# Post-norm transformer block on one Trainium2 core: two heads on the halves of TensorE's rows

## The chip, the core and the metric

The kernel runs on one core of a Trainium2 chip. Its engines are TensorE (PE, with its weight loads shown apart as PEld), VectorE (DVE), ScalarE (ACT), GpSimd (POOL) and SyncE (SP, which only issues DMAs here). The metric is device time of one execution in microseconds (us), the median of several runs.

## What is computed

One block for 16 sequences of 512 tokens and 128 channels: attention with 16 heads of width 8 (causal mask, a linear position bias, softmax), a residual and a layer norm, then a mixture of experts with two of eight experts for each token and one shared expert, again with a residual and a layer norm.

```python
q = (x @ q_w + q_b).reshape(Bx, Tx, NH, HD).transpose(0, 2, 1, 3)
kv = (x @ kv_w + kv_b).reshape(Bx, Tx, 2, NH, HD).transpose(2, 0, 3, 1, 4)
k, v = (kv[0], kv[1])
att = jnp.einsum('bhqd,bhkd->bhqk', q, k) * (1.0 / np.sqrt(HD))
att = att + build_alibi_bias(NH, Tx)[None]
att = jnp.where(causal[None, None], att, -jnp.inf)
att = jax.nn.softmax(att, axis=-1)
y = jnp.einsum('bhqk,bhkd->bhqd', att, v)
y = y.transpose(0, 2, 1, 3).reshape(Bx, Tx, Cx)
return y @ o_w + o_b
...
x = _layernorm(x + _L0_attn_ref(...))
x = _layernorm(x + _L0_ffn_ref(...))
```

## The kernel before

`attention` works through 16 sequences and keeps the normalized result and the router's logits in SBUF; `experts` then does the rest. The change touches `attention` alone.

**Scores in bf16.** q and k are each cut into three bf16 parts (high, rest, rest of the rest) whose nine products make a float32 product. One head's q and k stand in *stacks*: 128 rows (contraction), of which 72 hold the nine part products of width 8, 4 the position bias, 3 the negated row maximum (rows 96 to 98) and the others parts of the causal mask in steps of 16 tokens. The parts are written to DRAM by `store_parts` and read back, repeated, by `load_stack` (lines 286 to 301, SP's queue), a quarter of the heads at a time; the stacks are double buffered by sequence.

**Two passes over the scores.** For the row maxima, `max_bank` (lines 426 and 428) multiplies rows 0 to 95 of a head's stacks into a PSUM bank `maxed` (4 banks), and adds a causal mask to each diagonal block of 128 by a product of an identity with `causal`; DVE takes the maximum of a bank with one instruction (line 700). There are 40 banks for each sequence. The maxima go through a transposition (`m`, line 353), a split into three parts, and a DMA into rows 96 to 98 of the q stack (line 333). Then `unit` (line 444) makes the scores, transposed, less their maxima, into one of 2 banks `scores`; ACT takes the exponential of a bank (line 528), POOL zeroes what lies above the diagonal (line 566), and `weighted` (line 460) multiplies by the values, four heads at once, each in 32 of TensorE's columns, into the bank `pv`. A column of ones in `vaug` gives the softmax's sums. There are 40 units for each sequence, 10 for each quad of heads.

**Jobs.** Everything else of a sequence shares one PSUM bank, `misc`: transposing x (`xt`), projections `q`, `k`, `v` (lines 366, 369), the transposed and normalized y (`y0` to `y3`, `yn`), output projection `o` (line 389), layer norm `ln` (DVE, line 686), the transposed result `x1t` and the logits `lg` (line 398).

**What sets the order.** Step n works on several sequences at once: units of sequence n, row maxima of n+1 (30 banks) and n+2 (10 banks), jobs of n-1 to n+2. `plan(g)` gives for quad g one list of units, pv pieces, max banks and jobs, and every engine walks through that list in the same order, each item waiting on semaphores. A unit waits for the exponential of the unit two before it; a max bank for the DVE's maximum of the bank four before it.

**Layer norm.** After `o`, DVE adds the residual into `x_tiles` (674), takes bn_stats and bn_aggr (678, 682), POOL makes the reciprocal root (575, 578), DVE normalizes in place (686, four instructions); POOL copies the result away (582) and PE transposes it for the router.

Of the kernel before, what the change touches and what calls it, by code (L numbers as in the profile page):

```python
# [7 lines left out]
BF16 = mybir.dt.bfloat16  # L8
F32R = mybir.dt.float32r
I32 = mybir.dt.int32  # L10
U16 = mybir.dt.uint16
# [16 lines left out]
PROD = PARTS * PARTS * HD  # L28
PARTS_STORED = 16 * (1 + PARTS)
BIAS_ROWS = 4  # L30
CUT = 16
MAX_ROW = 96
STACK_ROWS = 128
# [10 lines left out]

def stack_constants():
# [4 lines left out]
    q = np.zeros((STACK_ROWS - PROD, NH, T), np.float32)  # L50
    k = np.zeros((STACK_ROWS - PROD, NH, T), np.float32)
# [4 lines left out]
    k[MAX_ROW - PROD:MAX_ROW - PROD + PARTS] = 1  # L56

    free = [*range(PROD + BIAS_ROWS, MAX_ROW), *range(MAX_ROW + PARTS, STACK_ROWS)]
    block = np.arange(T) // CUT
    for r, row in zip(range(T // CUT - 1), free, strict=False):  # L60
        q[row - PROD] = block == r
        k[row - PROD] = np.where(block > r, NEG, 0)
    assert len(free) >= T // CUT - 1
    return bf16_bits(q), bf16_bits(k)


def causal_constant():

    mask = np.triu(np.full((P, P), NEG, np.float32), 1)
    return bf16_bits(mask)  # L70
# [30 lines left out]


def segment(hh, kt):

    if kt == 0:
        return hh, 0, T
    if kt == 2:
        return 2 * QUAD + hh // 2, hh % 2 * 2 * P, 2 * P
    return QUAD + hh, 0 if kt == 1 else 3 * P, T - kt * P
# [7 lines left out]

MAX_AT = (10, 20, 30, 0)
# [3 lines left out]
def plan(g):  # L122

    score = "unit0 unit1 pv0 unit2 unit3 unit4 pv1 unit5 unit6 pv2 unit7 pv3 unit8 unit9".split()
    maxes = [f"max{MAX_AT[g] + n}" for n in range(10)]
    jobs = list(JOBS[g])
    keyed = []
    for rank, items in enumerate((score, jobs, maxes)):
        lead = 0.5 if rank < 2 else 0.05
        keyed += [((n + lead) / len(items), rank, n, x) for n, x in enumerate(items)]  # L130
    if g == 3:
        early = {"m": 0.08, "mr": 0.25}
        keyed = [(early.get(x, a), r, n, x) for a, r, n, x in keyed]
    return [x for *_, x in sorted(keyed)]

# [38 lines left out]
def attention(nc, io, dram, keep):  # L174

    with ExitStack() as ctx:
# [12 lines left out]
        causal = sb("causal", [P, P], BF16)  # L189
# [3 lines left out]
        wk = sb("wk", [P, C])  # L193
# [4 lines left out]
        vb = sb("vb", [P, C])  # L198
# [5 lines left out]
        qstack = [sb(f"qstack{n}", [P, NH, T], BF16) for n in range(2)]  # L204
        kstack = [sb(f"kstack{n}", [P, NH, T], BF16) for n in range(2)]
# [5 lines left out]
        wq_in = rest[0][:, 0:C]  # L211
# [15 lines left out]
        minus_half = sb("minus_half", [P, QT])  # L227
        eps = sb("eps", [P, QT])
        x1_tiles = sb("x1_tiles", [P, QT, C])
# [1120 lines left out]
```

## Time and profile before

| | |
|---|---|
| median of 3 runs | 1355.2 us (1354.33 to 1355.21) |
| the profiled execution | 1357.47 us, of which the span in the trace is 1355.4 us |
| attention | to about 795 us of the span; the experts after that |
| PE busy over the span | 87% |
| DVE, ACT, POOL busy | 63%, 57%, 45% |

The trace is one execution. "Busy" of PE is the union of its matmuls with modelled ends; what a matmul costs in a stream is read from the distance of the starts. An entry in square brackets is idle time of the engine before the row, and what ended it.

### The profile page before, as it was taken

The numbers are of one execution on the slowest core, as the hardware profiler recorded it, in microseconds if no ns is written. First come the engines' busy times: TensorE is split into PE (matmuls) and PEld (weight loads), VectorE is DVE, ScalarE is ACT, GpSimd is POOL, SyncE is SP. The second block draws the span as 40 slices with busy tenths as digits, with TensorE's granted clock in tenths as the row PEclk, the third lists the DMA queues.
The fourth block names the chain that finished last, engine by engine and source line by source line (L and its number), as shares of the span: only waits on it lengthen the run. The fifth ranks groups of instructions, "written<-read, shape, count | busy, mean of one in ns | idle before, by whom it ended". The sixth has DMA issues, their size and how long they took to land. (4 is left out here: it accounts for less than half of the span.)

```text
span 1355.4 us, 30224 instructions
## 1 busy us (share of the span) xinstructions
PE 1181.2 (87%) x9378; PEld 848.4 (63%) x9444; DVE 854.1 (63%) x2155; ACT 775.2 (57%) x1659; POOL 606.4 (45%) x1064
## 2 busy tenths in 40 slices
PE   2789999999999999999998738969999899998974
PEld 1445455545554555455554327959999799997864
DVE  3887778777877787878774254453333255563775
ACT  1166666666666666666666504556666566665442
POOL 0044434443444344444444406777600145551687
PEclk9799999999999999999999858999999999998998
DMA  6655343434443434344331043213322233332232
GB/s 154 146 120 112 81 103 91 110 80 103 96 109 76 107 96 108 74 107 99 96 89 28 9 108 114 82 65 99 108 60 58 61 85 105 104 105 72 72 85 73
DMA packets 144008, 123.63 MB, mean 91 GB/s; under 512 B 21625, under 2 KB 130361, under 8 KB 143674
## 3 DMA queue, kind: packets, MB, share of 16 engines
q1 hardware_dynamic: 128350, 99.14, 29.4%
q0 software_dynamic: 8192, 16.79, 4.3%
q10 hardware_dynamic: 7356, 6.29, 1.9%
q8 instruction: 62, 1.02, 0.3%
q14 instruction: 48, 0.39, 0.1%
HBM read 73.14 MB, written 44.04 MB: 86 GB/s over the span
## 5 line engine op out<-in xcount | busy, mean ns | idle before, releaser
L528 ACT ACTIVATE probs<-scores 128x512 f32<-128x512 f32 x640 | 363.8, 594 | 181.8 <-PE scores L444 176.3
L566 POOL TENSOR_SCALAR_AFFINE_SELECT probs<-probs 128x256 f32<-128x256 f32 (+1 forms) x640 | 237.6, 378 | 373.6 <-ACT probs L528 366.6
L426 PE MATMUL maxed<-kstack,qstack 96*128 96x512 bf16 (+3 forms) x1024 | 272.7, 308 | 25.8 <-DMA kstack<-k_parts 21.3
L992 DVE TENSOR_TENSOR e_hid<-e_gate,e_up_ps 128x352 f32<-128x352 f32 x208 | 108.2, 520 | 216.8 <-ACT e_gate L1250 188.4
L444 PE MATMUL scores<-qstack,kstack 128*128 128x384 bf16 (+3 forms) x960 | 213.9, 295 | 16.7 <-ACT probs L528 13.4
L700 DVE TENSOR_REDUCE maxA<-maxed 128x4 f32<-128x512 f32 x256 | 175.3, 685 | 72.2 <-PE maxed L428 71.7
L428 PE MATMUL maxed<-causal,identb 128*128 128x128 bf16 x1024 | 195.8, 223 | 0.0
L426 PEld LDWEIGHTS maxed<-kstack,qstack 96*128 96x128 bf16 x1024 | 101.2, 99 | 150.3 <-issue 60.0
L460 PE MATMUL pv<-probs,vaug 128*32 128x512 f32 (+3 forms) x2048 | 191.1, 446 | 0.1
L1173 PE MATMUL e_gate_ps<-e_w_in,e_xT 128*128 (+1 forms) x624 | 160.8, 367 | 23.7 <-DVE e_xT L997 22.7
L700 DVE TENSOR_REDUCE maxB<-maxed 128x4 f32<-128x512 f32 x256 | 174.1, 680 | 4.5 <-PE maxed L428 4.5
L1250 ACT ACTIVATE e_gate<-e_gate_ps 128x352 f32<-128x352 f32 x208 | 96.7, 465 | 121.1 <-PE e_gate_ps L1173 120.9
L444 PEld LDWEIGHTS scores<-qstack,kstack 128*128 128x128 bf16 x1024 | 83.2, 99 | 102.3 <-ACT probs L528 62.8
L1173 PE MATMUL e_up_ps<-e_w_in,e_xT 128*128 (+1 forms) x624 | 139.0, 332 | 0.0
L1173 PEld LDWEIGHTS e_gate_ps<-e_w_in,e_xT 128*128 128x128 f32 x624 | 99.8, 195 | 40.1 <-DVE e_xT L997 24.5
L1291 POOL DMA_INDIRECT e_raw_down<-y_sorted,e_place_best x64 | 62.8, 982 | 127.2 <-DMA y_sorted<-e_raw_down 115.3
L428 PEld LDWEIGHTS maxed<-causal,identb 128*128 128x128 bf16 x1024 | 102.5, 100 | 18.3 <-issue 9.9
L1173 PEld LDWEIGHTS e_up_ps<-e_w_in,e_xT 128*128 128x128 f32 x624 | 110.6, 197 | 0.0
L1191 PE MATMUL e_h_ps<-e_ident,e_hid 128*128 128x128 f32 x624 | 104.5, 277 | 0.7 <-DVE e_hid L992 0.7
L700 DVE TENSOR_REDUCE maxC<-maxed 128x4 f32<-128x512 f32 x128 | 87.2, 681 | 9.9 <-PE maxed L428 9.9
L1202 PE MATMUL e_y_ps<-e_w_down,e_running 128*128 (+3 forms) x624 | 87.0, 275 | 3.3 <-DVE e_total L1003 2.2
L1202 PE MATMUL e_y_ps<-e_w_down,e_counts 128*128 (+3 forms) x624 | 86.9, 275 | 0.0
(159 smaller groups left out, 1718.4 us busy)
## 6 DMA issues: line engine op xcount, KB each, us to landing
qstack<-q_parts SPq DMA_DIRECT2D x64, 288.0 KB
kstack<-k_parts SPq DMA_DIRECT2D x192, 96.0 KB
x_sorted<-zeros SPq DMA_DIRECT2D x32, 288.0 KB, 4.4
e_xs<-x_sorted SPq DMA_DIRECT2D x144, 64.0 KB
y_sorted<-e_raw_down SPq DMA_DIRECT2D x144, 64.0 KB, 1.9
q_parts<-parts SPq DMA_DIRECT2D x16, 384.0 KB
k_parts<-parts SPq DMA_DIRECT2D x48, 128.0 KB
xin<-in_x SPq DMA_DIRECT2D x16, 256.0 KB, 5.3
```

The lines of the kernel that those rows point to most:

```text
L426: pe.matmul(bank[:, col:col + (i + 1) * P], q[0:MAX_ROW, h, i * P:(i + 1) * P], ks[0:MAX_ROW, h, 0:(i + 1) * P], start=True, stop=False)
L428: last = pe.matmul(bank[:, col + i * P:col + (i + 1) * P], identb[:], causal[:], start=False, stop=True)
L444: last = pe.matmul(scores[n % SB][:, col:col + width], kstack[st.par(0)][:, h, kt * P:(kt + 1) * P], qstack[st.par(0)][:, h, kt * P:T], st ...
L460: last = pe.matmul(pv[hh * VW:(hh + 1) * VW, kt * P:T], vaug[st.par(off)][:, kt, g * QUAD + hh, :], probs[g % 2][:, at * T + col:at * T + ...
L528: act.activation(probs[g % 2][:, u * T:(u + 1) * T], scores[(UNITS * g + u) % SB][:], ACT.Exp).then_inc(S["exp_done"], 1)
L566: pool.affine_select(out=view, in_=view, compare_op=ALU.is_ge, fill=0.0, base=0, pattern=pattern, channel_multiplier=-1).then_inc(S["maske ...
L700: dve.tensor_reduce(out.rearrange("p a b -> p (a b)"), maxed[n % MB][:].rearrange("p (j t) -> p j t", t=P), AX.X, ALU.max).then_inc(S["max ...
L992: dve.tensor_tensor(hid[k][:, 0:F], gate[k][:], up_ps[k][:, 0:F], ALU.mult).then_inc(S["hid_done"], 1)
L1173: last = pe.matmul(bank[:, 0:F], xT[k][:, x_part, :], w_in[:, e, w, w_part, :].rearrange("p a f -> p (a f)"), start=n == 0, stop=n == 2)
L1191: last = pe.transpose(h_ps[:, j * P:(j + 1) * P], hid[k][:, j * P:(j + 1) * P], ident[:])
L1202: last = pe.matmul(y_ps[:, 0:C], hT[k][0:fw, j * P:(j + 1) * P], w_down[0:fw, e, j, :].rearrange("p a c -> p (a c)"), start=j == 0, stop=j ...
L1250: act.activation(gate[k][:], gate_ps[k][:, 0:F], ACT.Silu).then_inc(S["silu_done"], 1)
```

## The change

- Stacks of 64 rows for each head in place of 128: six part products (48 rows) in place of nine, 4 rows of position bias, 3 of maxima, 7 of causal mask in steps of 64 tokens. A head of even number lies in partitions 0 to 63, one of odd number in 64 to 127, and its matmuls are given that half of TensorE's rows.
- The list puts unit and max bank side by side, always `unit u, max u`, where the max bank is of a head in the other half. The causal mask of a bank is one product of all 128 rows over the last 128, 256 or 384 columns, in place of one or two of 128.
- The stacks are filled from the parts by 24 DMAs in SBUF, without DRAM, and there are three of them. The q and k weights are reordered on the host's side of the launch, which saves two copies at the start.
- The values are copied to `vaug` by ACT without their bias; the bias is added as ACT copies the normalized, transposed y. The layer norm's last step is four ACT instructions that write the kept result directly, with a shift that POOL makes (two small instructions more); POOL's copy is gone.
- `m` and `mr` move from after unit 0 and unit 2 of quad 3 to after max 1 and max 3.

```diff
-PROD = PARTS * PARTS * HD
+ROW_TILES, ROWS, SLOTS = 2, 64, 8
+Q_PARTS = (0, 1, 2, 0, 1, 0)
+K_PARTS = (0, 0, 0, 1, 1, 2)
+PROD = len(Q_PARTS) * HD
-CUT = 16
-MAX_ROW = 96
+MAX_ROW = PROD + BIAS_ROWS
+CUT = 64
+STACKS = 3
...
+def max_blocks(n):
+    quad, m = divmod(n, 10)
+    if m < QUAD:
+        return [(quad * QUAD + (m ^ 1), 3, 0)]
+    if m < 2 * QUAD:
+        h = quad * QUAD + (m - QUAD ^ 1)
+        return [(h, 2, 0), (h, 0, 3 * P)]
+    h = quad * QUAD + (m + 1) % 2
+    return [(h, 1, 0), (h + 2, 1, 2 * P)]
...
+        if x.startswith("unit"):
+            keyed += [(units / 10, 2, x), (units / 10, 3, f"max{MAX_AT[g] + units}")]
...
+    early = {"m": 0.2, "mr": 0.35} if g == 3 else {}
...
-                def store_parts(st):
...
+                def load_stack(st):
+                    buffer, done = st.stack(2), stack_loaded[st.stack(2)]
...
+                                        sp.dma_start(stack[row:row + HD, :, :],
+                                                     parts[tile * HD * SLOTS:(tile + 1) * HD * SLOTS, w, part, :]) \
+                                            .then_inc(done, 16)
...
-                        pe.matmul(bank[:, col:col + (i + 1) * P], q[0:MAX_ROW, h, i * P:(i + 1) * P],
-                                  ks[0:MAX_ROW, h, 0:(i + 1) * P], start=True, stop=False)
-                        last = pe.matmul(bank[:, col + i * P:col + (i + 1) * P], identb[:], causal[:],
-                                         start=False, stop=True)
+                        rows, slot = rows_of(h, MAX_ROW)
+                        pe.matmul(bank[:, col:col + (i + 1) * P], q[rows, slot, i * P:(i + 1) * P],
+                                  ks[rows, slot, 0:(i + 1) * P], start=True, stop=False, skip_group_check=True)
+                    at, mask = ((3 * P, slice(0, P)), (2 * P, slice(0, 2 * P)), (P, slice(P, T)))[n % 10 // QUAD]
+                    pe.matmul(bank[:, at:T], identb[:], causal[:, mask], start=False, stop=True,
...
+                                rows, slot = rows_of(g * QUAD + hh, ROWS)
                                 last = pe.matmul(scores[n % SB][:, col:col + width],
-                                                 kstack[st.par(0)][:, h, kt * P:(kt + 1) * P],
-                                                 qstack[st.par(0)][:, h, kt * P:T], start=True, stop=True)
+                                                 ks[rows, slot, kt * P:(kt + 1) * P],
+                                                 q[rows, slot, kt * P:T], start=True, stop=True)
...
+                    elif name == "v":
+                        copy(vaug[st.par(1)][:, :, :, 0:HD], misc[:].rearrange("p (i h d) -> p i h d", i=QT, d=HD), "v_ready")
...
+                        act.activation(ynT[:], misc[:], ACT.Identity, bias=vb[:, 0:1]).then_inc(S["ynT_ready"], 1)
+                    elif name == "ln":
...
+                            act.activation(keep["x1"][:, (st.number - 1) * QT + i, :], z[:, i, :], ACT.Identity,
+                                           bias=shift[:, i:i + 1], scale=rstd[:, i:i + 1]).then_inc(S["x1_done"], 1)
...
+                                pool.tensor_tensor(shift[:], minus_mean[:], rstd[:], ALU.mult).then_inc(S["shift_ready"], 1)
```

**PE, quad 0 of a step in the steady state.** `scores` are units, `maxed` from the stacks a max bank, `maxed<-causal,identb` its mask, `pv` the weighted sum, `xin` the transposition of x. Before:

```order
L426 MATMUL maxed<-kstack,qstack 128x512
L428 MATMUL maxed<-causal,identb 128x128
L444 MATMUL scores<-qstack,kstack 128x512
L353 MATMUL misc<-ident,xin 128x128 x4
L426 MATMUL maxed<-kstack,qstack 128x384
L428 MATMUL maxed<-causal,identb 128x128
L426 MATMUL maxed<-kstack,qstack 128x128
L428 MATMUL maxed<-causal,identb 128x128
L444 MATMUL scores<-qstack,kstack 128x512
L460 MATMUL pv<-probs,vaug 32x512 x4
```

The same place in the changed kernel, and on to the first unit of two pieces:

```order
L480 MATMUL scores<-qstack,kstack 128x512
L461 MATMUL maxed<-kstack,qstack 128x512
L464 MATMUL maxed<-causal,identb 128x128
L496 MATMUL pv<-probs,vaug 32x512 x4
L480 MATMUL scores<-qstack,kstack 128x512
L461 MATMUL maxed<-kstack,qstack 128x512
L464 MATMUL maxed<-causal,identb 128x128
...
L480 MATMUL scores<-qstack,kstack 128x384
L480 MATMUL scores<-qstack,kstack 128x128
L461 MATMUL maxed<-kstack,qstack 128x384
L461 MATMUL maxed<-kstack,qstack 128x128
L464 MATMUL maxed<-causal,identb 128x256
```

Unit and max bank now stand in pairs of the same widths, each pair followed by one product of all rows.

**PE, the end of quad 2 and the start of quad 3**, where the normalized rows (`x_tiles`, now `x_all`) and the row maxima (`rowmax`) are transposed. Before:

```order
L460 MATMUL pv<-probs,vaug 32x256 x4
L353 MATMUL misc<-ident,x_tiles 128x128 x4
L444 MATMUL scores<-qstack,kstack 128x256 x2
...
L426 MATMUL maxed<-kstack,qstack 128x512
L428 MATMUL maxed<-causal,identb 128x128
L444 MATMUL scores<-qstack,kstack 128x512
L353 MATMUL misc<-ident,rowmax 64x128
```

Now:

```order
L395 MATMUL misc<-ident,x_all 128x128 x4
L480 MATMUL scores<-qstack,kstack 128x256 x2
L461 MATMUL maxed<-kstack,qstack 128x256 x2
L464 MATMUL maxed<-causal,identb 128x384
L480 MATMUL scores<-qstack,kstack 128x512
L461 MATMUL maxed<-kstack,qstack 128x512
L464 MATMUL maxed<-causal,identb 128x128
L480 MATMUL scores<-qstack,kstack 128x512
L461 MATMUL maxed<-kstack,qstack 128x512
L464 MATMUL maxed<-causal,identb 128x128
L395 MATMUL misc<-ident,rowmax 64x128
```

The transposition of the rows moved from ahead of unit 8 to ahead of unit 9, that of the maxima behind one more unit and max bank.

## Rows read from the trace of the kernel before

**Rows 1.** Engines in 100 to 700 us: us, busy us of each engine, granted clock, DMA

```profile
sum 600.00, PE 554.93 PEld 313.95 DVE 473.78 ACT 380.81 POOL 265.85; mean PE 92.49 PEld 52.32 DVE 78.96 ACT 63.47 POOL 44.31
```

**Rows 2.** Timeline of POOL (start us, us, what): the layer norm's step, once a sequence

```profile
183.59 0.20 POOL L575 TENSOR_TENSOR var_eps<-mean_var,eps 128x4 f32<-128x4 f32 x1 [2.05 <-DVE mean_var L682]
228.91 0.20 POOL L575 TENSOR_TENSOR var_eps<-mean_var,eps 128x4 f32<-128x4 f32 x1 [1.75 <-DVE mean_var L682]
```

**Rows 3.** Timeline of PE in the steady state

```profile
408.10 0.27 PE L426 MATMUL maxed<-kstack,qstack 96*128 96x256 bf16 x1
408.21 0.22 PE L428 MATMUL maxed<-causal,identb 128*128 128x128 bf16 x1
408.36 0.85 PE L460 MATMUL pv<-probs,vaug 128*32 128x384 f32 x8
409.15 0.39 PE L426 MATMUL maxed<-kstack,qstack 96*128 96x512 bf16 x1
409.37 0.22 PE L428 MATMUL maxed<-causal,identb 128*128 128x128 bf16 x1
409.43 0.38 PE L444 MATMUL scores<-qstack,kstack 128*128 128x384 bf16 x2
409.65 0.33 PE L426 MATMUL maxed<-kstack,qstack 96*128 96x384 bf16 x1
409.82 0.22 PE L428 MATMUL maxed<-causal,identb 128*128 128x128 bf16 x1
409.88 0.22 PE L426 MATMUL maxed<-kstack,qstack 96*128 96x128 bf16 x1
409.93 0.22 PE L428 MATMUL maxed<-causal,identb 128*128 128x128 bf16 x1
```

**Rows 4.** Timeline of PE: four heads' pv, and one float32 projection

```profile
371.37 1.07 PE L460 MATMUL pv<-probs,vaug 128*32 128x512 f32 x8
372.36 0.39 PE L426 MATMUL maxed<-kstack,qstack 96*128 96x512 bf16 x1
...
385.89 1.13 PE L366 MATMUL misc<-xT,wk 128*128 128x512 f32 x2
386.85 0.38 PE L426 MATMUL maxed<-kstack,qstack 96*128 96x512 bf16 x1
```

**Rows 5.** Timeline of PE: the transposition of the maxima, into 64 columns

```profile
370.61 0.27 PE L353 MATMUL misc<-ident,rowmax 128*64 128x128 f32 x1 [0.88 <-DVE rowmax L711]
370.72 0.33 PE L426 MATMUL maxed<-kstack,qstack 96*128 96x384 bf16 x1
```

**Rows 6.** Waits: who for whom, us in total, times, longest

```profile
PE misc L353 <- DVE x_tiles L686: 23.0, 16, 4.8
PE maxed L426 <- DMA kstack<-k_parts: 21.3, 2, 15.9
PE misc L353 <- DVE rowmax L711: 13.5, 15, 1.2
PE scores L444 <- ACT probs L528: 13.4, 35, 1.2
```

**Rows 7.** Instructions by line and form: xcount, busy us, mean ns, idle before

```profile
L1265 ACT ACTIVATE e_raw_down<-e_y_ps 128x128 f32<-128x128 f32 x144 | 40.0, 278 | 31.0 <-PE e_y_ps L1202 30.7 <-issue 0.4
L484 ACT ACTIVATE yraw<-pv 128x512 f32<-128x512 f32 x64 | 38.1, 595 | 16.8 <-PE pv L460 16.8
L686 DVE TENSOR_SCALAR x_tiles<-x_tiles,mean_var,rstd 128x128 f32<-128x128 f32 x64 | 23.4, 425 | 2.8 <-POOL rstd L578 2.8
L638 DVE TENSOR_TENSOR vaug<-misc,vb 128x128 f32<-128x128 f32 x64 | 14.2, 284 | 13.2 <-PE misc L369 13.2
```

**Rows 8.** Timeline of the start: from the first parts to the first max bank

```profile
18.23 0.37 SPq L286 DMA_DIRECT2D q_parts<-parts  x1
...
24.39 1.35 SPq L301 DMA_DIRECT2D kstack<-k_parts  x3
...
29.61 0.59 PE L426 MATMUL maxed<-kstack,qstack 96*128 96x512 bf16 x1 [15.87 <-DMA kstack<-k_parts]
```

More of the change, by code:

```diff
@@ L42, in bf16_bits, with place_of, rows_of, by_place @@
     return (np.ascontiguousarray(a, np.float32).view(np.uint32) >> np.uint32(16)).astype(np.uint16)
+def place_of(h):
+    return h % ROW_TILES, h // ROW_TILES
+def rows_of(h, count):
+    tile, slot = place_of(h)
+    return slice(ROWS * tile, ROWS * tile + count), slot
+def by_place(a):
+    a = a.reshape(a.shape[:-1] + (SLOTS, ROW_TILES, HD))
+    n = a.ndim - 3
+    return np.ascontiguousarray(a.transpose(*range(n), n + 1, n + 2, n)).reshape(a.shape[:n] + (C,))
 def stack_constants():
@@ L55, in stack_constants @@
     k[2:4] = 1
-    k[MAX_ROW - PROD:MAX_ROW - PROD + PARTS] = 1
-    free = [*range(PROD + BIAS_ROWS, MAX_ROW), *range(MAX_ROW + PARTS, STACK_ROWS)]
+    k[MAX_ROW - PROD:CUT_ROW - PROD] = 1
     block = np.arange(T) // CUT
[L60 to L64, printed above, removed]
+    for r in range(T // CUT - 1):
+        q[CUT_ROW - PROD + r] = block == r
+        k[CUT_ROW - PROD + r] = np.where(block > r, NEG, 0)
+    assert CUT_ROW + T // CUT - 1 <= ROWS
+    return tuple(bf16_bits(a.reshape(-1, SLOTS, ROW_TILES, T).transpose(2, 0, 1, 3)) for a in (q, k))
 def causal_constant():
-    mask = np.triu(np.full((P, P), NEG, np.float32), 1)
-    return bf16_bits(mask)
+    mask = np.zeros((P, QT, P), np.float32)
+    mask[:, (0, 1, 3), :] = np.triu(np.full((P, P), NEG, np.float32), 1)[:, None, :]
+    return bf16_bits(mask.reshape(P, T))
 def max_stage(n):
@@ L124, in plan @@
     score = "unit0 unit1 pv0 unit2 unit3 unit4 pv1 unit5 unit6 pv2 unit7 pv3 unit8 unit9".split()
-    maxes = [f"max{MAX_AT[g] + n}" for n in range(10)]
     jobs = list(JOBS[g])
[L127 to L134, printed above, removed]
+    keyed, units = [], 0
+    for x in score:
+        if x.startswith("unit"):
+            keyed += [(units / 10, 2, x), (units / 10, 3, f"max{MAX_AT[g] + units}")]
+            units += 1
+        else:
+            keyed.append((units / 10, 1, x))
+    early = {"m": 0.2, "mr": 0.35} if g == 3 else {}
+    keyed += [(early.get(x, (n + 0.5) / len(jobs)), 0, x) for n, x in enumerate(jobs)]
+    in_order = []
+    for at, rank, x in sorted(keyed, key=lambda item: (-(-item[0] * 10 // 1), item[1])):
+        in_order.append(x)
+    return in_order
 READERS = {
@@ L364, in job @@
                             pe.wait_ge(S["const_ready"], CONSTS_READY)
-                        w = wq if name == "q" else wk
-                        pe.matmul(misc[:], w[:], xT[st.par(2)][:], start=True, stop=True).then_inc(S[name + "_ps"], 1)
+                        w = wq[:] if name == "q" else wk
+                        pe.matmul(misc[:], w, xT[st.par(2)][:], start=True, stop=True).then_inc(S[name + "_ps"], 1)
                     elif name == "v":
@@ L392, in job @@
                     elif name == "x1t":
[L393 to L394 removed]
+                        pe.wait_ge(S["x1_done"], st.at(-1, 4, 4))
+                        transposes([keep["x1"][:, (st.number - 1) * QT + i, :] for i in range(QT)], "x1T_ps")
                     elif name == "lg":
@@ L544, in _ @@
                 act.wait_ge(x_loaded[0], 16)
-                act.dma_start(qstack[0][PROD:, :, :].bitcast(U16), io["qstack_rows"]).then_inc(S["stack_rows_loaded0"], 16)
-                act.dma_start(kstack[0][PROD:, :, :].bitcast(U16), io["kstack_rows"]).then_inc(S["stack_rows_loaded0"], 16)
+                for stack, rows in ((qstack[0], io["qstack_rows"]), (kstack[0], io["kstack_rows"])):
+                    for tile in range(ROW_TILES):
+                        act.dma_start(stack[ROWS * tile + PROD:ROWS * (tile + 1), :, :].bitcast(U16), rows[tile]) \
+                            .then_inc(S["stack_rows_loaded0"], 16)
                 steps(act, body)
```

219 lines of the change are left out of this document (101 added, 118 removed).

## The prediction, written before the changed kernel ran

> **What bounds the kernel now.** First the busy shares by stretch, for 100 to 700 us, where attention runs in its steady state: PE 92%, DVE 79%, ACT 63% [rows 1]. Then the distance of one sequence to the next, from two instructions that come once in each: 228.91 - 183.59 = 45.3 us [rows 2]. In such a step DVE is busy for 0.79 x 45.3 = 35.8 us and ACT for 28.8 us; neither fills it. In the timeline of PE the reader should look at the starts, not at the busy times, which overlap: one matmul follows the other with no room between them [rows 3]. So PE's own list is the bound. The view of who waits for whom says how much of the step is waiting instead: for the normalized rows 23.0 us in 16 waits, of which the longest, 4.8, is the last sequence's, so 18.2 / 15 = 1.2 us a step; for the row maxima 13.5 / 15 = 0.9 us; for exponentials 13.4 / 15 = 0.9 us [rows 6]. That leaves 42.3 us of PE work in a step. The experts after 795 us are untouched, and I count nothing there.
>
> **Pairs of units and max banks.** By starts, 512 bf16 columns take 0.22 us, 384 take 0.17, 256 take 0.11, 128 take 0.055, with their small fixed parts [rows 3]. Before, a unit of 512, its max bank and one mask take 0.22 + 0.22 + 0.06 = 0.50 us. A unit in two pieces takes 0.22, and its bank with two masks 0.17 + 0.06 + 0.05 + 0.06 or, in halves, twice 0.11 + 0.06, both 0.34: together 0.56. A quad has four of the first and six of the second kind: 4 x 0.50 + 6 x 0.56 = 5.36 us.
>
> No matmul of the trace works on a half of the rows. The nearest are the four heads' pv, each in a quarter of the columns: 512 float32 columns for four heads take 0.99 us, while one projection of 512 float32 columns takes 0.96 [rows 4]. Four went in the time of one, so I take it that two halves do. They are issued in order, though, so the bank's first piece cannot start before the unit's last piece has. A pair of 512 takes 0.22 instead of 0.43; unit 384 + 128 with bank 384 + 128 takes 0.16 + 0.16 + 0.055 = 0.38; four pieces of 256 take 3 x 0.11 = 0.33. (The Trainium skill, page "TensorE: Matmul & The Clock Gate", Part 3, The mechanism, has tiles in other row groups start about 4 ns apart and run beside each other; the rows of pv agree for columns, and no row here shows it for rows of the array.)
>
> **Changing between halves and the whole.** The mask uses all 128 rows, so each pair is entered from and left to another form of the array. The trace has such a change around pv: mask to pv is 0.15 us where mask to the next unit is 0.06, so 0.09 more; and pv of 384 columns takes 0.79 until its successor, where four times 0.16 would be 0.64, so up to 0.15 for the four starts and leaving [rows 3]. Against that stands the transposition into 64 columns, whose successor starts 0.11 us later, no more than two passes over 128 columns [rows 5]. So a change costs between 0 and 0.15 us; I take 0.10 each way, since pv, like the halves, uses several parts of the array at once. (The Trainium skill, page "TensorEngine Tiling (Array Packing)", section Key Properties, speaks against the change: switching the tiling mode, not merely the tile, drains TensorE. The rows of pv agree, those of the 64 columns do not; by the rule the sum is the one below, without it the first rival's.)
>
> After: a pair of 512 is 0.22 + 0.10 + 0.055 + 0.10 = 0.475 us; the others 0.38 + 0.10 + 0.11 + 0.10 or 0.33 + 0.10 + 0.16 + 0.10, both 0.69. A quad is 4 x 0.475 + 6 x 0.69 = 6.04, less 4 x 0.10, because leaving pv is paid today as well: 5.64. That is 0.28 more than 5.36: four quads and 15 sequences make **+17 us**. The overlap saves 5.0 us a step, and 64 new changes of 0.10 take back 6.4.
>
> **The waits.** The normalized rows: DVE's four instructions, 4 x 0.43 [rows 7], go to ACT, where the nearest row, a copy of the same 128x128, takes 0.28; with two operands by partition up to DVE's 0.43, so 1.1 to 1.7 us. POOL makes two more small instructions of 0.20, the nearest of its rows [rows 2], so the chain gets between 0.2 shorter and 0.4 longer; it also no longer queues among the maxima on DVE, but behind an exponential. PE asks for the rows one unit and one bank, 0.69 us, later. Of 1.2 us some 0.4 stays: -0.8 a step, **-12** (bounds -18 and -3). Row maxima: asked for 0.475 us later: **-7** (-13 and 0). Behind ACT's new wait for the shift stand the exponentials, and PE's units behind those; behind POOL's two instructions stand its masks, which only the next quad's pv needs. ACT's step grows by 0.6 for the values, like any 128x512 copy [rows 7], and 1.1 to 1.7, to some 31 of 45 us; DVE's falls by (14.2 + 23.4) / 16 = 2.4 to 33.4. Neither is a bound, so I cost them at nothing while PE's list covers them. Waits for exponentials could go (-13), since unit and bank now alternate evenly, or grow by ACT's 2 us of additions in a third of the steps' time (+10): **-4**. Bias moved to another copy, a copy of POOL's gone: nothing on the path.
>
> **DMA.** 24 transfers of 64 KB on SP's queue take the place of four stores and sixteen loads. At 0.45 us an issue (1.35 / 3, rows 8) they take 10.8 us of a step's 45 and are first needed three quads later: no cost in the steady state. The rows of maxima, six transfers now, are issued from behind `mr`, six units or 6.8 us ahead of the next sequence's first unit; three of them have to land by then, and the price if they don't is a wait of that unit. At the start, the first bank waits from 18.23 until 29.61 us for stores and loads through DRAM [rows 8], and a second wait of 21.3 - 15.9 = 5.4 us is for the next sequence's [rows 6]. The new transfers start with the first part and end with the last, some 3 to 5 us sooner, and the second wait falls away: **-8** (-10 and 0). At the end nothing hides the longer layer norm of the last sequence: **+1**.
>
> **Sum.** 17 - 12 - 7 - 4 - 8 + 1 = -13 us. The profiled execution's span is 1355.4 us (1357.47 as timed, median 1355.2); taken from the median that is **1342 us**, 1.0% faster. With a change at 0.07 or 0.13 us the sum moves by 64 x 15 x 0.03 = 29 us either way, so this case alone reaches from 1313 to 1371.
>
> **Rivals.**
> - *Changing costs nothing.* For: the 64-column transposition. Against: pv on both sides. 64 x 15 x 0.10 = 96 us more are gained: 1246. But PE's list is then 42.3 + 1.1 - 6.4 = 37 us beside DVE's 33.4, and waits for maxima and exponentials come back; I give them 1 us a step: **1260**.
> - *The halves do not run beside each other* (slower). Place: the second matmul of each pair, which then starts as its unit's stream ends, with the changes paid for nothing. For: no row shows halves of rows at work. Against: pv's quarters. 5.0 x 15 = 75 us more, less 10 of waits that PE then covers: **1407**. It is slower than before as soon as under four fifths of the 5.0 us arrive, or equally when a change costs over 0.114 us.
> - *Neither overlap nor changes:* the halves run one after the other like whole matmuls. The pairs then cost what they cost now (masks of 0.98 us a quad for 16 x 0.06), and only waits and start move, -12 - 7 - 4 - 8 + 1: **1325**.
>
> **How the numbers follow.** The forecast has 0.50, the free changes 0.20, no overlap 0.22, neither 0.08. The range 1262 to 1400 holds all of the forecast's own and leaves out about half of the first rival's spread below and of the second's above. A measurement can tell about 0.2% from no change here. The forecast's own spread lies below that band for 0.34 of its 0.50, in it for 0.05, above for 0.11. Faster: 0.34 + 0.20 + 0.07 = 0.61; same 0.06; slower 0.11 + 0.22 = 0.33. Alone the likeliest case would be 1313 to 1371.
>
> **What would show it.** In the timeline of PE after: the bank's matmul of a pair of 512 should start within 0.02 us of the unit's (overlap), and the mask's start to the next unit's should be 0.15 us for 128 columns (change), not 0.06. Waits of PE for the normalized rows should fall to about 6 us, those for maxima to about 6. The distance of sequences should be about 44.6 us; 39 would speak for free changes, 49 for no overlap. First bank at about 25 us. DVE at 75%, ACT at 69%. The prediction is wrong if those two starts show something else, or if ACT's layer norm makes units wait for exponentials by more than 1.5 us a step.

## The result, and the profile after

The changed kernel takes 1397.64 us, median of 8 runs (1391.56 to 1403.01), beside 1356.06 us (1353.82 to 1358.31) for the kernel before: ratio 1.0301, 95% interval 1.0275 to 1.0327. It is slower by 3.0%; 1342 was forecast. The profiled execution has a span of 1395.7 us, 40.3 more than 1355.4.

Where they lie, by starts in the two timelines: until the first unit 90.65 us instead of 70.53, **+20.1**; from there to the first `var_eps` +3.7; thirteen steps on from it 590.95 instead of 586.35, **+4.6**; from there to the experts' first matmul 97.16 instead of 81.27, **+15.9**; the experts -4.0. So the steady state is hardly worse, and both ends are.

The page after, engines and TensorE's clock in 40 slices (before it was 9 in all slices of the steady state):

```profile
PE 1219.5 (87%) x9058; PEld 743.0 (53%) x9060; DVE 824.9 (59%) x2025; ACT 804.3 (58%) x1739; POOL 605.3 (43%) x1081
...
PEclk9998899989998999999899655998999999999998
```

Busy time in stretches (us from:to, length, then PE, PEld, DVE, ACT, POOL with their counts, granted clock, DMA share, GB/s); the first answers to [rows 1]:

```profile
100.00:700.00 600.00, 557.40 (x4614) 218.30 (x4613) 443.88 (x882) 400.28 (x759) 266.15 (x619) 0.94 0.37 61
...
294.00:306.70 12.70, 11.13 (x101) 4.96 (x99) 8.62 (x20) 8.79 (x18) 5.06 (x14) 1.00 0.51 86
306.70:317.00 10.30, 10.12 (x55) 2.31 (x56) 6.17 (x14) 5.62 (x12) 2.87 (x9) 0.50 0.02 4
...
767.60:788.00 20.40, 18.12 (x88) 5.22 (x89) 1.65 (x6) 8.92 (x16) 6.47 (x17) 0.50 0.18 43
```

PE is as busy as before, DVE at 74%, ACT at 67%. What is new is the clock: 0.94 on average, and 0.50 (1.2 GHz) in 11 stretches between 120 and 750 us and in most of the last step. POOL's step [rows 2], once at the full clock and once over such a stretch:

```profile
301.94 0.20 POOL L631 TENSOR_TENSOR var_eps<-mean_var,eps 128x4 f32<-128x4 f32 x1 [2.27 <-DVE mean_var L720]
349.38 0.20 POOL L631 TENSOR_TENSOR var_eps<-mean_var,eps 128x4 f32<-128x4 f32 x1 [2.27 <-DVE mean_var L720]
...
394.36 0.20 POOL L631 TENSOR_TENSOR var_eps<-mean_var,eps 128x4 f32<-128x4 f32 x1 [2.26 <-DVE mean_var L720]
438.23 0.20 POOL L631 TENSOR_TENSOR var_eps<-mean_var,eps 128x4 f32<-128x4 f32 x1 [2.26 <-DVE mean_var L720]
```

47.44 us and 43.87. The first twelve steps take 549.0 us; at 43.87 each they would take 526.4, so the falls cost 22.6 us and eat the 17.7 that these steps would otherwise gain on the 544.1 of before.

That gain is PE's own list, not its waits. What PE waits for in one step without a fall, first before (364.82 to 410.12 us), then after (394.36 to 438.23 us):

```profile
PE misc L353 <- DVE x_tiles L686: 1.1, 1, 1.1
PE misc L353 <- DVE rowmax L711: 0.9, 1, 0.9
PE misc L353 <- ACT probs L528: 0.5, 1, 0.5
PE scores L444 <- ACT probs L528: 0.5, 2, 0.3
PE misc L353 <- issue: 0.2, 1, 0.2
```

```profile
PE misc L395 <- ACT x_all L563: 1.5, 1, 1.5
PE scores L480 <- ACT probs L579: 0.8, 2, 0.5
PE scores L480 <- DVE maxA L734: 0.5, 1, 0.5
PE scores L480 <- DVE rowmax L743: 0.3, 1, 0.3
```

Together 3.2 us before and 3.1 after: the waits changed places and kept their sum, while the work went from 42.1 to 40.8 us a step.

PE's timeline at the full clock [rows 3]:

```profile
401.98 0.39 PE L480 MATMUL scores<-qstack,kstack 64*128 64x512 bf16 x1
401.99 0.39 PE L461 MATMUL maxed<-kstack,qstack 52*128 52x512 bf16 x1
402.30 0.23 PE L464 MATMUL maxed<-causal,identb 128*128 128x128 bf16 x1
402.47 0.39 PE L480 MATMUL scores<-qstack,kstack 64*128 64x512 bf16 x1
...
403.06 0.33 PE L480 MATMUL scores<-qstack,kstack 64*128 64x384 bf16 x1
403.06 0.33 PE L461 MATMUL maxed<-kstack,qstack 52*128 52x384 bf16 x1
403.23 0.22 PE L480 MATMUL scores<-qstack,kstack 64*128 64x128 bf16 x1
403.24 0.22 PE L461 MATMUL maxed<-kstack,qstack 52*128 52x128 bf16 x1
403.39 0.28 PE L464 MATMUL maxed<-causal,identb 128*128 128x256 bf16 x1
403.60 0.85 PE L496 MATMUL pv<-probs,vaug 128*32 128x384 f32 x8
```

Unit and bank start together, in pieces too: the bank's first piece (403.06) does not wait for the unit's last (403.23). The mask starts 0.32 us after a pair of 512, 0.22 for the columns and 0.10 for the change; its 128 columns and the way back to the next unit are another 0.17.

PE ahead of and behind a fall of the clock, and ACT at the same place of another step:

```profile
303.84 0.34 PE L464 MATMUL maxed<-causal,identb 128*128 128x384 bf16 x1
305.65 0.63 PE L395 MATMUL misc<-ident,x_all 128*128 128x128 f32 x4 [1.48 <-ACT x_all L563]
...
307.01 0.60 PE L480 MATMUL scores<-qstack,kstack 64*128 64x512 bf16 x1
...
307.62 0.29 PE L464 MATMUL maxed<-causal,identb 128*128 128x128 bf16 x1
```

```profile
393.80 1.14 ACT L579 ACTIVATE probs<-scores 128x512 f32<-128x512 f32 x2 [0.73 <-PE scores L480]
396.27 1.65 ACT L563 ACTIVATE x_all<-z,shift,rstd 128x128 f32<-128x128 f32 x4 [1.33 <-POOL shift L640]
397.83 0.57 ACT L579 ACTIVATE probs<-scores 128x512 f32<-128x512 f32 x1
```

PE idles 1.48 us for the normalized rows; 1 us later a unit of 512 columns takes 0.60 instead of 0.39. On ACT, 1.33 us of waiting for the shift and 1.65 of work stand between two exponentials.

The start [rows 8], and a late wait at the end:

```profile
12.57 4.11 SPq L346 DMA_DIRECT2D qstack<-parts  x6
...
27.16 1.26 SPq L346 DMA_DIRECT2D kstack<-parts  x2
```

```profile
42.08 0.58 PE L461 MATMUL maxed<-kstack,qstack 52*128 52x512 bf16 x1 [28.07 <-DMA kstack<-parts]
42.59 0.29 PE L464 MATMUL maxed<-causal,identb 128*128 128x128 bf16 x1
...
768.28 0.60 PE L480 MATMUL scores<-qstack,kstack 64*128 64x512 bf16 x1 [1.80 <-DMA qstack<-mparts]
```

The 24 copies start early, as forecast, but PE's wait for the last ends 14 us after its issue. From 16 to 28 us they move at 66 GB/s, at which their 1.57 MB take 24 us (an estimate). From 28.46 us on SP also issues the constant rows of the other two stacks, and the DMA share goes from 0.57 (20 to 28 us) to 1.05 (28 to 32 us); what that adds to the wait was not tested. From the first bank on 512 columns take 0.51 to the mask, so the PE is at 1.2 GHz, and stays there until 95 us. (The page's clock column begins with the first record of a change, here at 95.09; ahead of it the column prints 1.00, and the durations tell.)

### The profile page after: what moved, and what is told of

It is laid out like the page before. It is cut to its first block and busy times, and to the rows that moved or that the text cites. A ratio compares the mean times of both kernels' runs of the same rounds, so it can differ in the third digit from the quotient of the medians.

```text
span 1395.7 us, 29425 instructions
## 1 busy us (share of the span) xinstructions
PE 1219.5 (87%) x9058; PEld 743.0 (53%) x9060; DVE 824.9 (59%) x2025; ACT 804.3 (58%) x1739; POOL 605.3 (43%) x1081
## 5 line engine op out<-in xcount | busy, mean ns | idle before, releaser
L620 POOL TENSOR_SCALAR_AFFINE_SELECT probs<-probs 128x256 f32<-128x256 f32 (+1 forms) x640 | 241.0, 382 | 391.7 <-ACT probs L579 383.4
L461 PE MATMUL maxed<-kstack,qstack 52*128 52x512 bf16 (+3 forms) x1024 | 269.8, 325 | 28.1 <-DMA kstack<-parts 28.1
L480 PE MATMUL scores<-qstack,kstack 64*128 64x128 bf16 (+3 forms) x1024 | 258.3, 320 | 34.1 <-ACT probs L579 17.6
L734 DVE TENSOR_REDUCE maxA<-maxed 128x4 f32<-128x512 f32 x256 | 171.1, 686 | 96.4 <-PE maxed L464 92.0
L496 PE MATMUL pv<-probs,vaug 128*32 128x512 f32 (+3 forms) x2048 | 212.4, 491 | 0.0
L480 PEld LDWEIGHTS scores<-qstack,kstack 64*128 64x128 bf16 x1024 | 65.7, 95 | 250.3 <-ACT probs L579 157.2
L734 DVE TENSOR_REDUCE maxB<-maxed 128x4 f32<-128x512 f32 x256 | 168.2, 684 | 35.1 <-PE maxed L464 33.5
L464 PE MATMUL maxed<-causal,identb 128*128 128x128 bf16 (+2 forms) x640 | 183.4, 287 | 0.0
L464 PEld LDWEIGHTS maxed<-causal,identb 128*128 128x128 bf16 x640 | 62.2, 97 | 159.6 <-issue 159.6
L461 PEld LDWEIGHTS maxed<-kstack,qstack 52*128 52x128 bf16 x1024 | 67.3, 95 | 42.3 <-issue 33.0
```

Source lines behind the costliest of these rows:

```text
L461: pe.matmul(bank[:, col:col + (i + 1) * P], q[rows, slot, i * P:(i + 1) * P], ks[rows, slot, 0:(i + 1) * P], start=True, stop=False, skip_ ...
L464: pe.matmul(bank[:, at:T], identb[:], causal[:, mask], start=False, stop=True, skip_group_check=True).then_inc(S["max_ready"], 1)
L480: last = pe.matmul(scores[n % SB][:, col:col + width], ks[rows, slot, kt * P:(kt + 1) * P], q[rows, slot, kt * P:T], start=True, stop=True)
L496: last = pe.matmul(pv[hh * VW:(hh + 1) * VW, kt * P:T], vaug[st.par(off)][:, kt, g * QUAD + hh, :], probs[g % 2][:, at * T + col:at * T + ...
L620: pool.affine_select(out=view, in_=view, compare_op=ALU.is_ge, fill=0.0, base=0, pattern=pattern, channel_multiplier=-1).then_inc(S["maske ...
L734: dve.tensor_reduce(out.rearrange("p a b -> p (a b)"), maxed[n % MB][:].rearrange("p (j t) -> p j t", t=P), AX.X, ALU.max).then_inc(S["max ...
```

## Experiments

Each edit is to the changed kernel unless it says otherwise; ratios are to the kernel before, with 95% intervals.

### What ScalarE's layer norm does

**Later transposes.**

```diff
-("yn", "o", "ln", "x1t"), ("m", "mr", "lg")
+("yn", "o", "ln"), ("x1t", "m", "mr", "lg")   # "x1t" at 0.1 of quad 3
```

> The transposes of the normalized rows stand two units later (behind unit 0 of the fourth quad); all else is the changed kernel's, 1397.6 us. In its trace the PE idles 1.48 to 1.65 us ahead of them in every step, and the clock then falls to 1.2 GHz in 11 stretches of 3.4 or 10.2 us between 100 and 720 us; steps are 43.87 us with no fall in them and 44.0 to 47.5 with one. Theory A (the idle time brings the falls): wait and falls go together, steps of 42.2 to 42.6 us, 13 x 3 = about 40 us less, 1350 to 1362 us, granted clock 1.00 from 120 to 700 us. Theory B (work on one half of the rows, and the drains between, let the clock fall, and the wait is only a wait): 13 x 1.5 = about 20 us less, 1375 to 1382 us, still some 10 falls. Theory C (the exponentials, held up on ScalarE behind the layer norm, take the wait's place): under 10 us less, 1388 to 1398 us, units waiting for exponentials where the transposes stood.

Measured 1404.53 us (1.034, 1.031 to 1.037): slower, where even theory C had it up to 10 us faster. What theory C names did happen: the wait of the transposes is gone and stands at the units:

```profile
PE scores L480 <- ACT probs L579: 38.3, 52, 1.9
```

against 11.5 us in 27 waits between 100 and 700 us of the changed kernel. The exponentials were late all along, hidden behind the first wait.

**Layer norm on VectorE again.**

```diff
-act.activation(keep["x1"][...], z[:, i, :], ACT.Identity, bias=shift[:, i:i + 1], scale=rstd[:, i:i + 1])
+dve.tensor_scalar(keep["x1"][...], z[:, i, :], mean_var[:, i, 0:1], rstd[:, i:i + 1], ALU.subtract, ALU.mult)
```

> One part undone: the layer norm's last operation is on VectorE again (four operations that subtract the mean and scale, out of GpSimd's two columns without the two operations for the shift); v's copy and its bias stay on ScalarE. Theory A (the chain through GpSimd and ScalarE keeps the PE waiting, and the clock falls behind that wait): the chain is shorter by GpSimd's two operations (0.6 us) and by a part of ScalarE's 1.65 us, so the wait of 1.5 us is about 0.5 us, falls are few, about 25 to 35 us less: 1363 to 1373 us. Theory B (the falls are from work on one half): 13 x 1 = 13 us less, 1385 us, falls stay. If the layer norm's place doesn't matter: 1397 us.

Measured 1367.41 us (1.0101, 1.0074 to 1.0127): 30 us of the 41.6, theory A. Steps are 43.3 to 44.9 us. Between 120 us and the last step the clock falls 6 times, for 3.4 us each. PE's wait is down to 1.03 us a step:

```profile
PE misc L395 <- DVE x_all L713: 13.4, 13, 1.4
```

**Both.**

> Both edits together: the layer norm's last operation on VectorE (alone 1367.4 us), and the transposes of the normalized rows two units later (alone, with the layer norm on ScalarE, 1404.5 us, slower than 1397.6). With the layer norm on VectorE the PE still waits 13.4 us in 13 steps for it, and the clock falls 7 times for 3.4 us. Theory A (ScalarE's queue was the hold: behind the layer norm's wait stood the exponentials): the wait goes and nothing comes in its place, no or few falls, steps of 42.2 to 42.6 us instead of 43.3 to 44.9, 1346 to 1355 us. Theory B (moving the transposes is itself bad, whoever makes the rows): 1370 to 1375 us. Theory C (the exponentials or the maxima are late next and take the wait): 1362 to 1368 us.

Measured 1366.33 us (1.0078, 1.0054 to 1.0101): theory C. The next job in the same bank, the row maxima, takes the wait over, with steps of 44.4:

```profile
PE misc L395 <- DVE rowmax L739: 16.0, 13, 1.2
```

**The chain one unit earlier, layer norm on ScalarE.**

```diff
-early = {"m": 0.2, "mr": 0.35} if g == 3 else {}
+early = {2: {"yn": 0.05, "o": 0.25}, 3: {"m": 0.2, "mr": 0.35}}.get(g, {})
```

> The changed kernel (1397.6 us) with two jobs one unit earlier in the third quad: the transposes of the normalized sums and the projection behind them; the layer norm stays on ScalarE, in its place, and the transposes of its rows stay in theirs. So the statistics are there about 1.1 us sooner, and ScalarE, which in the changed kernel idles 1.3 us a step for GpSimd's shift with the exponentials queued behind, should find it ready. Theory A (ScalarE held by the chain is what costs 30 us, as the run with the layer norm on VectorE had it): wait ahead of the transposes 0.3 to 0.6 us instead of 1.5, few falls of the clock, steps near 43 us, 1365 to 1380 us. Theory B (the four operations of 1.65 us themselves hold the exponentials, whenever they start): 1388 to 1398 us.

Measured 1374.59 us (1.0119, 1.0099 to 1.0139; one of its four runs took 1795.33 us and is not in the ratio): theory A, 23 us from two moved jobs. Steps at the full clock 43.23, and four falls of 3.4 us where there were eleven, up to 10.2. With 23 of the 30 us back while the work stays on ScalarE, it is the waiting in its queue that costs, more than the work there.

**The same with the layer norm on VectorE.**

> Layer norm on VectorE (alone 1367.4 us, a wait of 1.03 us a step ahead of the transposes, 7 falls of 3.4 us) and the two jobs one unit earlier. The transposes and the row maxima stay in their places, so no wait is moved to the maxima, as it was where the transposes stood later (1366.3 us). Theory A (what is left of the wait goes with the chain's start): steps of 42.3 to 42.8 us, no falls, 13 x 1 = 13 us less: 1350 to 1358 us, about the kernel before. Theory B (the exponentials and maxima take its place, as in that run): 1362 to 1368 us.

Measured 1366.42 us (1.0095, 1.0057 to 1.0133), no less than with the layer norm alone, though its profiled run, 1359.24 us, has steps of 43.13 and one fall; the runs spread over 16 us. The wait ahead of the transposes is 13.7 us in 13 as without it, so it is not the chain's start that binds there.

**ScalarE's part alone, in the kernel before** (layer norm, v's copy and bias moved; nine products, no halves).

> The kernel before (1356 us) with one part of the change alone: the layer norm's last operation, v's copy and the v bias on ScalarE; nine products, no halves, loads and order as before. Theory A (the layer norm's operations stand in ScalarE's queue and hold the exponentials behind them for about 3 us a step, whatever the products): steps of 46.5 to 48 us instead of 45.3, 1372 to 1392 us. Theory B (it hurts only where the PE's own list is shorter than the chain): the PE's list of 42.3 us covers most of it, 1352 to 1362 us.

Measured 1364.18 us (1.0047, 1.0031 to 1.0064), between the two bounds: steps of 45.78 instead of 45.30. The same move costs 7 us under the longer list, and two short falls of the clock instead of eleven, although PE's transposes wait for the normalized rows no less than in the changed kernel: 20.7 us in 13 waits between 100 and 700 us, 1.6 us a step.

### Halves that can't overlap

```diff
-return [(quad * QUAD + (m ^ 1), 3, 0)]
+return [(quad * QUAD + m, 3, 0)]   # and so for the other two kinds of bank
```

> The changed kernel with each bank in the same half of the rows as the unit ahead of it, so that the two can't run beside each other; nothing else. From the trace: a pair of 512 columns takes 0.32 us to the mask and would take 0.53; 40 pairs a step by 0.21 us are 8.5 us. If overlap is worth what the starts show: steps of 50 to 53 us, 1490 to 1530 us. If other waits bound the step and the overlap is mostly cover: under 50 us more, below 1450 us.

Measured 1494.54 us (1.0995, 1.093 to 1.1059): overlap is worth 97 us, steps of 49.73. Its clock (columns as above):

```profile
77.00:175.00 98.00, 95.80 (x351) 27.62 (x350) 46.89 (x78) 33.12 (x60) 18.65 (x47) 0.50 0.21 36
176.00:500.00 324.00, 317.24 (x2309) 135.05 (x2306) 224.63 (x443) 202.66 (x375) 129.32 (x304) 1.00 0.35 58
```

PE is busy for 98% in both. It stayed at 1.2 GHz for 99 us with hardly any idle time (banks alone at first, units among them from 90.9 us on), and then at 2.4 GHz for 331.

### Why the clock stays down at both ends

**Idle products at both ends.**

```diff
+if not st.has(0): pe.matmul(scores[n % SB][:], identb[:], causal[:], start=True, stop=True)   # behind a bank
+if not st.has(1): pe.matmul(maxed[n % MB][:], identb[:], causal[:], start=True, stop=True)    # behind a unit
```

> Idle work is added: one product of 128 rows by 512 columns behind each of the 80 banks that run with no units beside them at the start, and behind each of the 40 units that run with no banks at the end; it writes PSUM that nobody reads. It costs 0.21 us at the full clock, 0.43 at the half: 120 x 0.2 to 0.4 = 25 to 50 us of PE time if nothing else changes. In the changed kernel banks alone run at 1.2 GHz from 42.08 to 95.09 us (a 512-column bank to its mask 0.51 to 0.54 us, in the steady state 0.32), and units alone at 1.2 GHz for most of 767 to 815 us. Theory A (work on one half of the rows keeps the clock down): the clock rises a few us after the first bank and stays up at the end, the first unit comes at 78 to 86 us instead of 90.65, the end 5 to 12 us sooner: 1375 to 1392 us, faster in spite of more work. Theory B (the clock is down because the PE waits for VectorE and the exponentials there, whichever rows work): slower by 10 to 40 us, 1407 to 1437 us.

Measured 1409.13 us (1.0407, 1.0365 to 1.0449). The clock rose at 61.6 us, and at the end it was full from 785 to 833 us but for 3.4, so theory A has the clock right. The time has theory B: the first sequence's 40 banks were through at 82.9 us, in the changed kernel at 82.0, so the added products took what the clock gave. Then PE waited until 87.3 for the second sequence's copies, which the changed kernel did not do. At the end, too, the added work took the gain: 96.6 us from the thirteenth step's end to the experts, beside 97.16.

**At the start alone, on all rows and on half of them.**

```diff
-pe.matmul(scores[n % SB][:], identb[:], causal[:], start=True, stop=True)
+pe.matmul(scores[n % SB][:], identb[rows, :], causal[rows, :], start=True, stop=True)   # 64 rows, the next bank's half
```

> The changed kernel (1397.6 us) with idle products behind the 80 banks at the start alone, 128 rows by 512 columns each; nothing added at the end. In the run with them at both places the matmuls went to 2.4 GHz at about 61.6 us, in the changed kernel at 95.1, though the PE is busy for 10.00 of 10 us in both from 50 us on. Theory A (rows at work count, not busy time): the same here, first sequence's banks through at about 82 us; then the second sequence's copies bind, so the total is 1392 to 1402 us. Theory B (the added busy time did it): as with 64 rows.

> The same idle products, as many and as long, with 64 rows instead of 128, in the half in which the next bank runs, so that they can't run beside it. Theory A (rows at work count, not busy time): the matmuls stay at 1.2 GHz until units run beside banks, at 95 us or later, each bank 0.43 us longer for nothing: first unit at 105 to 112 us, 1410 to 1425 us. Theory B (busy time counts, whatever the rows): 2.4 GHz from about 60 us on, first unit at 90 to 95 us, 1392 to 1402 us.

Measured 1404.03 us (1.0356, 1.0331 to 1.0381) with 128 rows and 1418.04 (1.0466, 1.0433 to 1.0499) with 64. Timeline of PE at the same time, first with 128, then with 64:

```profile
75.22 0.39 PE L461 MATMUL maxed<-kstack,qstack 52*128 52x512 bf16 x1
75.54 0.23 PE L464 MATMUL maxed<-causal,identb 128*128 128x128 bf16 x1
75.61 0.38 PE L467 MATMUL scores<-causal,identb 128*128 128x512 bf16 x1
75.92 0.39 PE L461 MATMUL maxed<-kstack,qstack 52*128 52x512 bf16 x1
```

```profile
75.58 0.63 PE L461 MATMUL maxed<-kstack,qstack 52*128 52x512 bf16 x1
76.15 0.29 PE L464 MATMUL maxed<-causal,identb 128*128 128x128 bf16 x1
76.37 0.61 PE L469 MATMUL scores<-causal,identb 64*128 64x512 bf16 x1
76.77 0.63 PE L461 MATMUL maxed<-kstack,qstack 52*128 52x512 bf16 x1
```

Theory A: busy without a gap in both, yet with 64 rows it stays at 1.2 GHz until 120 us and the first unit comes at 113.6 us. Here work on half of the rows did not bring the clock up where as much work on all rows did.

### The first bank

**Two queues.**

```diff
-if order[n] == part:
+if order[n] == part and not (st.first(2) and w):   # k's twelve copies issued by ScalarE
```

> For the first sequence alone the twelve copies into k's stack are issued by ScalarE's queue instead of SP's, beside SP's twelve for q. In the changed kernel the first bank starts at 42.08 us behind the last of 24 copies, issued at 27.8 us by a queue that needs 0.61 us each. Theory A1 (the one queue holds them up): first bank at 30 to 34 us, 8 to 12 us less, 1386 to 1390 us. Theory A2 (the copies of 1 KB pieces themselves are slow, wherever they are issued, 1.5 MB at some 63 GB/s): first bank at 40 to 42 us, 1396 to 1398 us. The rest of the trace as before.

Measured 1397.15 us (1.0312, 1.0287 to 1.0337); first bank at 47.81 us, later than with one queue. The issuing queue is not what holds the copies: from 16 to 20 us they move at 67 GB/s with two queues and at 66 with one. The edit has a side effect, though: SP, free sooner, issues the other stacks' constant rows from 20.84 us on instead of 28.46, among the copies, so the 47.81 us is no price of the queue alone.

**By way of DRAM, in 12 loads of 24, 16 or 8 rows, and in 24 loads of 8 rows.**

```diff
-sp.dma_start(stack[row:row + HD, :, :], parts[tile * HD * SLOTS:(tile + 1) * HD * SLOTS, w, part, :])
+sp.dma_start(stored[w, part], parts[:, w, part, :])                  # six stores, then
+sp.dma_start(qstack[buffer][row:row + HD, :, :], mine[0, Q_PARTS[n]])   # loads in pieces of 8 KB
```

> The changed kernel (1397.6 us) with the stacks' rows going by way of DRAM again: six stores of 128 partitions by 1 KB, then twelve loads in pieces of 8 KB that repeat a part where it is needed more than once, in place of 24 copies within SBUF in pieces of 1 KB. In the changed kernel these 1.5 MB move at about 63 GB/s (some 61 pieces a us, 127 ns each), the first bank starts at 42.08 us, and two queues made it 47.81 us. Theory A (the small pieces are slow): stores from 12.6 to about 21 us, loads in some 9 us, first bank at 32 to 36 us, the second sequence's banks 8 to 14 us sooner too, first unit at 76 to 84 us instead of 90.65: 1383 to 1391 us, steps as before. Theory B (it is the order: the first bank now waits for all 16 heads, before for four): first bank at 38 us or later, gain under 4 us.

> By way of DRAM again, but each load fills one block of 8 rows (24 loads) instead of 24, 16 or 8 rows with repeated parts (12 loads). Bytes, stores, pieces of 8 KB and waits are those of the run by DRAM that took 1557 us and in which the PE waited 100.5 us for the loads; while those loads ran, the DMA engines' mean share was 0.15, and 0.58 while the changed kernel's copies into 8 rows ran. Theory A (how many DMA engines work on a transfer hangs on its outermost count, 3, 2 or 1 blocks there, 8 rows here): share near 0.5, 1.5 MB in 10 to 15 us, the waits in the steps gone, first bank at 36 to 41 us: 1380 to 1398 us. Theory B (8 KB pieces, or the trip through DRAM, are slow by themselves): waits of 8 us a step stay, 1500 us or more. The Trainium skill, page "DMA: Bandwidth & Descriptors", section "Why a DMA increments its semaphore by 16 and not by 1", says that a transfer takes the largest number of engines, at most 16, that divides the outermost counts of both its sides; theory A is that rule at work here.

Measured 1557.41 us (1.1444, 1.1373 to 1.1516) and 1521.39 (1.1211, 1.1185 to 1.1237). Neither run went as theory A had it: nothing can be loaded before the last part is stored, and the loads then take over 20 us, so that in every step the PE waits for them (first kernel, 100 to 850 us):

```profile
PE maxed L467 <- DMA kstack<-parts_kept: 100.5, 12, 9.5
```

The trace agrees with the rule named there, on the number of engines (the Trainium skill, page "DMA: Bandwidth & Descriptors", section "Why a DMA increments its semaphore by 16 and not by 1": a four-byte completion for each of the 8 pieces of a load of 8 rows, about 3 for 28 pieces with 12 loads), but the time hardly follows it: 66 GB/s with 24 loads (396 to 402 us) and 79 with 12 (408 to 411 us), beside 69 for the changed kernel's copies (329 to 341 us). So some 65 to 80 GB/s into these few rows came out by either route and either size of piece; why is open. With the layer norm on VectorE and its chain earlier, the 24 loads took 1520.76 us.

**First sequence by halves** (even heads' copies, then their 20 banks, then the rest).

> The changed kernel with the first sequence alone taken by halves: the twelve copies for the heads of the lower rows first, then the twelve for the upper, and its 40 banks in the same order, the first twenty behind the first twelve copies alone. The pieces stay 1 KB. The 24 copies end at about 42 us; at an even rate from 12.6 us on, twelve end at 27 to 31 us. Theory A (the end is set by when the first bank can start, since banks at 1.2 GHz take about 0.9 us each, 20 of them 18 us, and the rest of the copies is hidden behind them): first bank at 28 to 32 us, first unit at 78 to 82 us instead of 90.65, 1386 to 1390 us. Theory B (the second sequence's copies set the first unit: in the run with idle products the PE was through with the first sequence at 82.4 us and waited for them until 87.3): first unit at 86 to 89 us, 1393 to 1396 us.

Measured 1385.47 us (1.0205, 1.0184 to 1.0226), 12 us less; first unit at 80.84 us:

```profile
26.86 0.58 PE L486 MATMUL maxed<-kstack,qstack 52*128 52x512 bf16 x1 [12.93 <-DMA kstack<-parts]
```

Theory A: what the first bank waits for was too much, all 16 heads instead of four.

### Together

> The three edits together: layer norm on VectorE, the two jobs one unit earlier, the first sequence by halves. If the gains add (30, 10 to 15, 4 to 11 us): 1340 to 1355 us, at or below the kernel before (1356 us). If the start doesn't give (theory B of the run by halves) and the waits only move: 1360 to 1366 us.

Measured 1358.24 us, median of 10 (1.0003, 0.9984 to 1.0022): the gains add, and the kernel is level with the one before. Against it the first unit is 10 us late, the end 11.5 us long, and thirteen steps of 563.1 us instead of 586.35 give that back.

> The three edits (1358.2 us against 1356.5 before, 1.0003 by the comparison of runs) with the idle products of 128 rows at the start. With the three edits the first bank starts at 27.0 us, the matmuls are at 1.2 GHz until 86.6 us, and the PE waits 5.3 us for the second sequence's copies at 66.8 to 72.1 us. If the clock rises 20 us after the first bank, and the second sequence's projections come sooner with it: first unit 3 to 8 us sooner, 1349 to 1355 us, faster than the kernel before by 0.1 to 0.5%. If the copies bind alone: 1356 to 1360 us.

Measured 1359.54 us (1.0034, 1.0016 to 1.0053): the clock rose at 45.9 us, and nothing was gained: with these products or without, PE waits until about 72 us for the second sequence's copies. No version here beats the kernel before.

## Why the prediction was wrong, point by point

In short: PE's list did better than forecast, by some 40 us. What failed is the waits, which kept their sum in a step without a fall where -23 was forecast in all, the start with +20.1 in place of -8, the end with +15.9 in place of +1, and the clock, which no term has and which took 22.6 us of the steps.

- **Overlap: right, and undersized.** Starts 0.00 to 0.01 us apart, as the sign named. The step that failed within it is "the bank's first piece cannot start before the unit's last piece has": 384 + 128 takes 0.33 to the mask with the change in it, not 0.38 + 0.10, and four pieces of 256 take 0.33, not 0.33 + 0.10. (The Trainium skill, page "TensorE: Matmul & The Clock Gate", Part 3, The mechanism, has tiles of other row groups start some 4 ns apart and run beside each other: the trace agrees, within the 0.01 us that it resolves.) The 5.0 us a step given for the overlap is 5.3 by the prediction's own pieces.
- **Changes: right.** 0.10 each way; mask to next unit 0.17 where 0.15 was named. (The Trainium skill, page "TensorEngine Tiling (Array Packing)", Key Properties, has a change of the tiling mode drain TensorE: the trace agrees for 64-row and 32-column tiles, with these 0.10 us.) With both, a quad is 4 x 0.49 + 4 x 0.55 + 2 x 0.60 = 5.36 us, less the 4 x 0.10 that the prediction takes off for leaving pv: 4.96 beside 5.36 before. The **+17** comes out as -24 by these starts and as about -20 by the steps (15 steps with 40.8 us of work instead of 42.1). The rivals of free changes and of no overlap both fall; the second gave 1407, near the measured time, by a mechanism that the starts refute.
- **Normalized rows, -12: failed.** They cost 29.2 us in 16 waits instead of 23.0 [rows 6]. The step is "behind ACT's new wait for the shift stand the exponentials ... I cost them at nothing while PE's list covers them". It does not: 30 us went with the layer norm back on VectorE, 23 with its chain moved earlier.
- **Row maxima, -7: failed in sum.** Their transposition waits no more, against 13.5 us, but now units wait for DVE's maxima: 7.3 us in 14 waits for `maxA` and 1.5 in 5 for `rowmax` between 100 and 700 us. **Exponentials, -4: wrong sign**, 17.6 us against 13.4.
- **The start, -8: failed.** "24 transfers ... first needed three quads later" holds in the steps; at the start "end with the last part, some 3 to 5 us sooner" looked at issue and not at landing: 42.08 us instead of about 25.
- **The clock: absent.** No term has it. It cost 22.6 us in the steps, and it stood at 1.2 GHz through most of the last step, where the **+1** was +15.9. There (753.02 to 850.18 us, before 724.62 to 805.9) 397 matmuls kept PE busy for 63.57 us where 396 took 50.70, at a mean granted clock of 0.66 beside 0.79; the waits grew from 30.0 to 33.1 us. So most of the +15.9 is the clock, and some 3 us are waits. Between first bank and first unit, +7.7, its part stays open: with the clock up, the added products and then the second sequence's copies took its place.
- DVE 75% and ACT 69% were right (74 and 67). The range, 1262 to 1400, held the time at its upper end by luck: no term or rival that reaches there is what happened.

## What to carry to other kernels

Ask of every wait that is moved into an engine's queue what stands behind it there, and of every list that gets shorter what the engine will then wait for: covers vanish with the work that was saved. Read a change of tile shape at the places where the shape works alone, first and last steps above all, where the clock here stayed at 1.2 GHz. Time a transfer to its landing, and count how much of it the first user has to wait for.

## What the runs showed of the hardware

- TensorE rose to 2.4 GHz 19 us after the first bank with idle products of 128 rows, and not within the 71 us of banks alone with as many of 64 rows, busy without a gap in both.
- Matmuls on different halves of the rows start out of the order in which they were issued: 403.06, 403.06, 403.23, 403.24 us for pieces issued unit, unit, bank, bank.
- A wait of 1.1 us a step brought no fall of the clock in the kernel before (14.8 us in 13 waits), 1.6 us (20.7 in 13) brought two with the layer norm on ScalarE and whole rows, 1.5 us brought eleven after the change, and 1.0 to 1.05 us with halves one to six. What exactly decides is open.
